# Two normalisations on ScalarE, the skip term on TensorE, a second half's softplus in wide operations, and a reordered start of a state loop

### What does this kernel compute?

```python
xz = jnp.einsum('bld,ed->ble', hidden_states, in_proj_w)
x, z = jnp.split(xz, 2, axis=-1)
...
x_conv = jnp.einsum('bldk,dk->bld', windows, conv_w) + conv_b
x_act = jax.nn.silu(x_conv)
x_dbl = jnp.einsum('bld,ed->ble', x_act, x_proj_w)
dt, Bc, Cc = jnp.split(x_dbl, [DT_RANK, DT_RANK + D_STATE], axis=-1)
dt = jax.nn.softplus(jnp.einsum('blr,dr->bld', dt, dt_proj_w) + dt_proj_b)
A = -jnp.exp(A_log)
def step(h, inp):
    dA = jnp.exp(dt_t[:, :, None] * A[None])
    dBx = dt_t[:, :, None] * B_t[:, None, :] * x_t[:, :, None]
    h = h * dA + dBx
    y = jnp.einsum('bdn,bn->bd', h, C_t)
    return (h, y)
...
y = ys.transpose(1, 0, 2) + x_act * D
y = y * jax.nn.silu(z)
return jnp.einsum('bld,md->blm', y, out_proj_w)
...
# around it: x = _layernorm(x + layer(x)), (x - m) / sqrt(v + eps)
```

### Which lines change?

The norms (1, 1) and (2, 0) are applied by ScalarE as `rstd * y + shift`, with epsilon, the sign and `shift` worked out by GpSimd; `D x` is added in PSUM by TensorE with a diagonal matrix that GpSimd prepares; the second half's softplus is taken in operations over all four groups at once. Ahead of the loop VectorE, not GpSimd, multiplies dt and x of the first half, one residual moves ahead of the dt additions, the wait for the sparsified FFN moves behind the absolute values and exponentials, and the statistics of the last four FFN tiles move into iteration 0. Not shown: places in memory (`late_e` is now four groups wide, over `taps`), new semaphores, one shared semaphore in place of two for the stored rows, and the two memsets of constants.

```diff
 LATE_X = [7, 8, 9, 11]
+BY_SCALAR = [(1, 1), (2, 0)]
 LAST = SCORES.index(score_jobs(len(PHASES) - 1)[0])
...
                 pool.wait_ge(stats_ready, n)
+                if (layer, h) in BY_SCALAR:
+                    nc.gpsimd.tensor_tensor(mv[:, tts, 1], mv[:, tts, 1], epsilon[:, :], ALU.add).then_inc(shift_ready, 1)
+                    nc.gpsimd.tensor_tensor(mv[:, tts, 0], mv[:, tts, 0], minus_one[:, :], ALU.mult).then_inc(shift_ready, 1)
+                    pool.wait_ge(shift_ready, 3 * BY_SCALAR.index((layer, h)) + 2)
                 nc.gpsimd.tensor_tensor(rstd[:, tts], mv[:, tts, 1], minus_half[:, tts], ALU.pow).then_inc(rstd_ready, 1)
+                if (layer, h) in BY_SCALAR:
+                    pool.wait_ge(rstd_ready, n)
+                    nc.gpsimd.tensor_tensor(shift[:, tts], mv[:, tts, 0], rstd[:, tts], ALU.mult).then_inc(shift_ready, 1)
...
             nc.gpsimd.memset(xd_rows[BC:2 * BC, :], 1.0).then_inc(ones_row, 1)
+            pool.wait_ge(ones_row, 1)
+            nc.gpsimd.tensor_tensor(skips[:, :, :], ident[:, :].unsqueeze(1).broadcast_to([P, KI, P]),
+                                    cols[:, COLS["skip"][0]:COLS["skip"][1]].unsqueeze(2).broadcast_to([P, KI, P]),
+                                    ALU.mult).then_inc(skips_ready, 1)
-            def times_x(h):
+            def times_x():
                 for k in range(KI):
-                    pool.wait_ge(dt_done, h * KI + k + 1)
-                    nc.gpsimd.tensor_tensor(dtx[:, k, h * TH:(h + 1) * TH], dt_[:, k, h * TH:(h + 1) * TH],
-                                            xa[:, k, h * TH:(h + 1) * TH], ALU.mult).then_inc(u_done, 1)
-                pool.wait_ge(u_done, (h + 1) * KI)
+                    pool.wait_ge(dt_done, KI + k + 1)
+                    nc.gpsimd.tensor_tensor(dtx[:, k, TH:T], dt_[:, k, TH:T], xa[:, k, TH:T], ALU.mult).then_inc(u_done, 1)
+                pool.wait_ge(u_done, NH * KI)
...
-            times_x(0)
+            pool.wait_ge(u_done, KI)
             state_input(0)
...
                 if i == NS - 2:
-                    times_x(1)
+                    times_x()
                 if i == NS + 6:
...
                 if h and n == 0:
-                    pe.wait_ge(y_part, h * KI)
+                    pe.wait_ge(ym_ready, h * KI)
                 for k in range(KI):
...
+            def skip_term(h):
+
+                pe.wait_ge(skips_ready, 1)
+                for k in range(KI):
+                    nc.tensor.matmul(ps[:, 4 + k, :], skips[:, k, :], xa[:, k, h * TH:(h + 1) * TH], start=False, stop=False)
+
             def mamba_out(tt):
...
                     pe.wait_ge(z_ready, NH * KI)
-                if tt >= TPH:
-                    pe.wait_ge(y_part, KI + 2)
                 for k in range(KI):
...
                     accumulate(i - 1)
+                if i % NS == NS - 1:
+                    skip_term(i // NS)
                 if 0 <= i - 1 < KI:
...
             def late_exp(k):
-                e = late_e[k % 2]
+                e = late_e[:, k, :]
                 act.wait_ge(dtp_ready, KI + k + 1)
-                if k >= 2:
-                    act.wait_ge(sp_d_used, k - 1)
                 nc.scalar.activation(e, ps[:, 0, :], ACT.Abs).then_inc(act_own, 1)
...
-            def softplus_ln(h, l, w):
+            def softplus_ln():
                 for k in range(KI):
-                    act.wait_ge(sp_w_ready, h * KI + k + 1)
-                    if h:
-                        act.wait_ge(sp_d_used, k + 1)
-                    nc.scalar.activation(l[:, k, :], w[:, k, :], ACT.Ln).then_inc(sp_ln, 1)
+                    act.wait_ge(sp_w_ready, k + 1)
+                    nc.scalar.activation(sp_l[:, k, :], sp_w[:, k, :], ACT.Ln).then_inc(sp_ln, 1)
+
+            def late_ln():
+                act.wait_ge(sp_d_used, 1)
+                nc.scalar.activation(late_w, late_w, ACT.Ln).then_inc(sp_ln, 1)
+
+            def normalise(layer, h):
+                act.wait_ge(shift_ready, 3 * BY_SCALAR.index((layer, h)) + 3)
+                for tt in range(h * TPH, (h + 1) * TPH):
+                    nc.scalar.activation(x_tok[:, tt, :], y_tok[:, tt, :], ACT.Identity, bias=shift[:, tt:tt + 1],
+                                         scale=rstd[:, tt:tt + 1]).then_inc(norm_ready, 1)
...
             take_rows(0)
-            act.wait_ge(kept_ready, NH * FB)
             for k in range(KI + 1):
...
                     softplus_exp(k - 1)
-            softplus_ln(0, sp_l, sp_w)
+            act.wait_ge(kept_ready, NH * FB)
+            softplus_ln()
...
                         spread_c(i)
+                    if KI * i + k == 3:
+                        normalise(1, 1)
+                    if KI * i + k == 4:
+                        features(1, 1)
                     if KI * i + k in LATE_X:
                         take_late_x(LATE_X.index(KI * i + k))
-                if i == 0:
-                    features(1, 1)
+                if i == NS + 7:
+                    normalise(2, 0)
                 if 0 <= i - 3 < KI:
...
                 if i == 13:
-                    softplus_ln(1, late_w, late_w)
+                    late_ln()
                 if 0 <= i - 13 < KI:
...
                     last = nc.vector.bn_aggr(mv[:, tt, :], stats[:, tt, :])
+                if (layer, h) in BY_SCALAR:
+                    last.then_inc(stats_ready, 1)
+                    return
                 link(last)
...
-            def late_softplus(k):
+            def late_softplus():
-                t = slice(TH, T)
-                dve.wait_ge(sp_w_ready, KI + k + 1)
-                link(nc.vector.scalar_tensor_tensor(out=late_e[k % 2], in0=late_w[:, k, :], scalar=-1.0, in1=late_e[k % 2],
-                                                    op0=ALU.add, op1=ALU.subtract))
-                nc.vector.tensor_tensor(dt_[:, k, t], dt_[:, k, t], late_e[k % 2], ALU.subtract).then_inc(sp_d_used, 1)
+                dve.wait_ge(sp_w_ready, NH * KI)
+                link(nc.vector.scalar_tensor_tensor(out=late_e, in0=late_w, scalar=-1.0, in1=late_e, op0=ALU.add, op1=ALU.subtract))
+                nc.vector.tensor_tensor(dt_[:, :, TH:T], dt_[:, :, TH:T], late_e, ALU.subtract).then_inc(sp_d_used, 1)
             def late_dt():
-                dve.wait_ge(sp_d_used, KI)
-                for k in range(KI):
-                    dve.wait_ge(sp_ln, KI + k + 1)
-                    nc.vector.tensor_tensor(dt_[:, k, TH:T], dt_[:, k, TH:T], late_w[:, k, :], ALU.add).then_inc(dt_done, 1)
+                dve.wait_ge(sp_d_used, 1)
+                dve.wait_ge(sp_ln, KI + 1)
+                nc.vector.tensor_tensor(dt_[:, :, TH:T], dt_[:, :, TH:T], late_w, ALU.add).then_inc(dt_done, KI)
...
                 softplus_first(k)
+            down_residual(TPH + 1)
             for k in range(KI):
                 softplus_last(k)
-            for tt in range(TPH + 1, NT):
+            for k in range(KI):
+                dve.wait_ge(dt_done, k + 1)
+                nc.vector.tensor_tensor(dtx[:, k, 0:TH], dt_[:, k, 0:TH], xa[:, k, 0:TH], ALU.mult).then_inc(u_done, 1)
+            for tt in range(TPH + 2, NT):
                 down_residual(tt)
-            statistics(1, 1)
             def gate_y(h):
...
                 dve.wait_ge(dBx_ready, 2 * (h + 1) * NS)
-                for k in range(KI + 1):
-                    if k < KI:
-                        if h:
-                            dve.wait_ge(y_last, k + 1)
-                        elif k == 0:
-                            dve.wait_ge(y_acc, NS)
-                            dve.wait_ge(y_acc_pool, NS)
-                        nc.vector.scalar_tensor_tensor(out=dtx[:, k, t], in0=xa[:, k, t], scalar=cc("skip", k),
-                                                       in1=ps[:, 4 + k, :], op0=ALU.mult, op1=ALU.add).then_inc(y_part, 1)
-                    if h and k == 1:
-                        dve.wait_ge(gates_ready, 1)
-                    if k:
-                        dve.wait_ge(y_part, h * KI + k)
-                        nc.vector.tensor_tensor(dtx[:, k - 1, t], dtx[:, k - 1, t], sz[:, k - 1, t], ALU.mult).then_inc(ym_ready, 1)
+                for k in range(KI):
+                    if h:
+                        dve.wait_ge(y_last, k + 1)
+                        if k == 0:
+                            dve.wait_ge(gates_ready, 1)
+                    elif k == 0:
+                        dve.wait_ge(y_acc, NS)
+                        dve.wait_ge(y_acc_pool, NS)
+                    nc.vector.tensor_tensor(dtx[:, k, t], ps[:, 4 + k, :], sz[:, k, t], ALU.mult).then_inc(ym_ready, 1)
...
                                                  h_last[:, k, n:n + 1] if h else 0.0, ALU.mult, ALU.add).then_inc(scanned, 1)
-                    if k == 1 and 0 <= i - 10 < KI:
-                        late_softplus(i - 10)
+                    if k == 1 and i == 0:
+                        statistics(1, 1)
+                    if k == 1 and i == 13:
```

(30 more changed lines are left out.)

### What does the profiler show before the change?

One profiled execution on the slowest core, in us unless ns is written; L12 is line 12 of the kernel. 1 busy time (PEld: TensorE's weight loads), 2 busy tenths in 40 slices (PEclk: granted clock), 3 DMA queues, 4 the chain that ended last, 5 costly groups with the idle time before them and its releaser, 6 DMA issues.

```text
span 721.7 us, 8140 instructions
## 1 busy us (share of the span) xinstructions
PE 592.9 (82%) x2534; PEld 313.7 (43%) x2534; DVE 521.3 (72%) x834; ACT 325.7 (45%) x612; POOL 292.8 (41%) x204
## 2 busy tenths in 40 slices
PE   5789999989998989929997776677577999899950
PEld 2455444435543743614432222342133677577740
DVE  1778978844446679788889999999999858233226
ACT  2315576657323134516576565244454442333313
POOL 1000000020200000396887668688886001677634
PEclk9979999999999999868999789798989999999985
DMA  4869200000200000121212113121321493333323
GB/s 157 213 174 268 100 2 3 2 2 1 95 1 0 1 0 5 45 67 59 84 63 91 59 45 109 53 85 60 97 86 36 134 269 115 95 103 100 99 92 135
DMA packets 25824, 57.80 MB, mean 80 GB/s; under 512 B 4179, under 2 KB 10067, under 8 KB 24276
## 3 DMA queue, kind: packets, MB, share of 16 engines
q1 hardware_dynamic: 20919, 46.95, 21.4%
q0 software_dynamic: 3232, 8.23, 3.7%
q10 hardware_dynamic: 1632, 2.10, 1.0%
HBM read 47.73 MB, written 9.44 MB: 79 GB/s over the span
## 4 chain that ended last, share of the span: by engine, by line
PE 45%; DVE 34%; issue 10%; ACT 5%; POOL 3%; DMA 2%; DVEq 0%; POOLq 0%; SPq 0%; ACTq 0%
DVE arena L1707 15%; PE ps L870 6%; PE ps L1126 5%; PE ps L786 5%; DVE arena L1479 4%; PE ps L771 4%; PE ps L1144 4%; PE ps L753 3%; PE ps L880 3%; PE ps L985 2%; PE ps L704 2%; PE ps L1046 1%; DVE x_tok L1518 1%; PE ps L888 1%; POOL arena L643 1%
## 5 line engine op out<-in xcount | busy, mean ns | idle before, releaser
L985 PE MATMUL ps<-arena,ident 128*128 128x512 f32 x256 | 135.5, 671 | 51.8 <-DVE arena L1720 39.0
L643 POOL TENSOR_TENSOR arena<-arena 128x1024 f32<-128x1024 f32 x64 | 151.6, 2388 | 14.9 <-DVE arena L1707 11.5
L1707 DVE TENSOR_TENSOR_SCAN arena<-ps,arena 128x512 f32<-128x512 f32 x128 | 150.2, 1232 | 2.9 <-ACT ps L1330 2.9
L1330 ACT ACTIVATE ps<-arena,cols 128x512 f32<-128x512 f32 x128 | 87.7, 688 | 111.2 <-DVE arena L1707 111.2
L1188 ACT ACTIVATE arena<-ps 128x512 f32<-128x512 f32 (+1 forms) x152 | 81.5, 577 | 65.8 <-PE ps L774 50.3
L985 PEld LDWEIGHTS ps<-arena,ident 128*128 128x128 f32 x256 | 51.8, 212 | 129.5 <-issue 56.7
L1479 DVE TENSOR_REDUCE arena<-ps 128x1 f32<-128x512 f32 (+3 forms) x152 | 91.1, 655 | 15.9 <-PE ps L756 8.6
L599 POOL DMA_DIRECT2D arena<-arena x8 | 4.7, 582 | 147.3 <-DVE arena L1474 147.3
L753 PE MATMUL ps<-arena 96*128 96x512 bf16 (+3 forms) x192 | 59.4, 346 | 4.6 <-DVE arena L1479 4.3
L870 PE MATMUL ps<-x_feat,arena 128*128 128x512 f32 x128 | 56.6, 594 | 3.2 <-DVE arena L1579 1.9
L1720 DVE TENSOR_TENSOR arena<-arena,ps 128x1536 f32<-128x1536 f32 x31 | 54.4, 1754 | 4.9 <-PE ps L985 4.0
(11 more groups left out here) (201 smaller groups left out, 956.7 us busy)
## 6 DMA issues: line engine op xcount, KB each, us to landing
arena<-bc_rows SPq DMA_DIRECT2D x64, 256.0 KB, 3.3
arena<-in_w_gu SPq DMA_DIRECT2D x4, 1408.0 KB
scratch<-arena SPq DMA_DIRECT2D x8, 384.0 KB, 3.4
arena<-scratch SPq DMA_DIRECT2D x16, 192.0 KB, 4.2
arena<-in_w_dn SPq DMA_DIRECT2D x4, 704.0 KB
arena<-scratch SPq DMA_DIRECT2D x16, 128.0 KB, 4.1
arena<-results SPq DMA_DIRECT2D x4, 512.0 KB, 5.1
x_feat<-in_x_feat ACTq DMA_DIRECT2D x4, 256.0 KB, 5.8
```

Source lines behind the costliest of these rows:

```text
L643: nc.gpsimd.tensor_tensor(dBx[:, i % 2, k:k + 2, :], dtx[:, k:k + 2, h * TH:(h + 1) * TH], b_of(i).unsqueeze(1).broadcast_to([P, 2, TH]), ...
L985: mm = nc.tensor.matmul(ps[:, 4 + k, :], ident[:, :], hc[:, i % 2, k, :], start=(n == 0), stop=(n == NS - 1))
L1330: nc.scalar.activation(ps[:, 2 + k % 2, :], dt_[:, k, h * TH:(h + 1) * TH], ACT.Exp, scale=a_neg[:, k, n:n + 1]).then_inc(dA_ready, 1)
L1707: nc.vector.tensor_tensor_scan(hs[:, i % 2, k, :], ps[:, 2 + k % 2, :], dBx[:, i % 2, k, :], h_last[:, k, n:n + 1] if h else 0.0, ALU.mult ...
```

### How fast was the old version?

| what | us |
|---|---|
| median of 3 runs | 722.88 |
| the profiled execution: time, span | 723.47, 721.7 |
| VectorE busy, whole span | 521.3 (72%) |
| TensorE busy, whole span | 592.9 (82%) |
| ScalarE, GpSimd busy | 325.7, 292.8 |
| stretch 400 to 450: TensorE, VectorE, ScalarE, GpSimd busy | 36.11, 49.70, 29.91, 37.65 |
| stretch 500 to 540: the same | 26.31, 39.79, 19.63, 34.92 |
| first recurrence of the loop, start | 311.88 |
| last recurrences of the loop, start and length of four | 556.40, 4.80 |
| four-element-wide GpSimd power of the norms (L612), mean | 1.067 |
| first gate: start, end | 451.69, 459.14 |
| last gate: start, end | 563.43, 568.47 |
| four additions of the second half's logarithms (L1633), from 430.23 | 4.72 |

### Did it help?

New time over old: 0.9707, so faster.

The changed kernel takes 701.08 us, the median of 4 runs (700.0 to 704.38), beside 722.64 us for the kernel before (722.25 to 723.7): a ratio of 0.9707, 95% interval 0.9672 to 0.9742, or 21.6 us less by the medians.

The account below looks back on a forecast made before the run. VectorE was taken as the limit in both halves of the state loop, except 326 to 366 us, where TensorE is full. Terms: 6 + 6.6 - 1.8 + 1 + 4.8 + 2.2 + 2 - 0.4 = 20.4 us, giving 702.5 us, range 695 to 712.

Parts of the forecast that it names:

- start: Ahead of the loop and first norm: late projection on TensorE about 6 us earlier; gain at 366 us 6, not 11.
- late softplus: Second half's softplus in the loop: four late steps costing 13.8 us become two wide operations of about 7.2 us.
- last addition of dt: Third wide operation in the loop: perhaps 3.7 us in place of 4.72, a gain of 1 us.
- first gate: First gate in the loop: falls from 7.45 us to 2.6, a gain of 4.8 us.
- last gate: Last gate, at the loop's end: gives 2 us.
- second norm: Second normalisation with its epsilon step: leaves VectorE with 1.88 + 0.4, a gain of 2.2 us.
- GpSimd's four small operations: At the first norm, ahead of ScalarE's four operations: about 1 us each.
- ScalarE's logarithm: Behind the wide softplus: logarithm, table loads and a gate copy follow instead of overlapping; 1.8 us given back.
- skip products: TensorE's eight lie in its idle time, though the last four may delay the last accumulation by 0.4 us.
- GpSimd starving VectorE in every iteration: Slower case: VectorE waits for inputs, 0.7 us for 32 iterations, giving 725 us; chance of slower 0.03.

### Why was the prediction right, and which of its steps were not?

The prediction was 702.5 us, range 695 to 712, and faster at 0.95; the kernel took 701.08 us. The total is right partly because errors cancelled. The forecast gain was 20.4 us; the medians are 21.6 us apart and the two traces 23.5. Beside the traces the terms were off by 3.9 us (start), 1.9 (late softplus), 1.3 (last addition of dt) and 0.3 (first gate) on the low side, and by 2.6 (last gate) and 0.2 (second norm) on the high side; the last 1.4 us, in the experts and the output, are within the spread between traces.

**The main cause.** Operations of VectorE whose tensor operands all lie in SBUF ran beside GpSimd's products of 2.4 us each and took turns with them, and the change took most of them out of that company. Two pairs of runs show it. With the norm (1, 1) back on VectorE, its four operations took 7.33 us and the kernel 707.28 us; with the same four operations there and GpSimd held until they were done, they took 1.36 us and the kernel 701.33, as fast as with the norm on ScalarE (701.08); the first two ran on different chips and are 4.4 us apart by their ratios to the kernel before. With the second half's softplus cut into narrow pairs, one in each of four iterations, the kernel took 709.42 us; with the same narrow pairs all in iteration 13 it took 700.76. By the two traces some 10 of the 23.5 us come from the loop's start, where this norm stood, and 9 from that softplus.

A plain addition of 128x512 elements lasts 0.69 us alone and 2.71 us when a product of GpSimd's runs, and in the changed kernel GpSimd's product was itself held by the wide VectorE operation and lasted 4.39 us in place of 2.36. The Trainium skill, page SBUF — State Buffer, section "Who interferes with whom", has the rule behind this: VectorE's second pair of ports is GpSimd's too, a VectorE instruction with two SBUF inputs contends for it with a GpSimd instruction that reads SBUF, one in a two-port mode contends with GpSimd as well, and whichever starts first blocks the other for the whole instruction. The traces agree for the additions, which have two SBUF inputs. In which mode the norm's operations ran, with one tensor input, no trace here shows.

**TensorE sets the stretch behind the start, so the gain there is that of its late projection: right in kind, too small in size.** The prediction had 6 us, the trace 10.2, and at iteration 8 still 9.9. It counted GpSimd's four small operations at about 1 us each, from the mean of the power operation. Only the power takes that (1.01 us); the addition and multiplication of 128x4 ahead of it and the multiplication behind took 0.20 us each, so the chain took 1.7 us (309.75 to 311.48) instead of 4. It also put the first recurrence at 308.3, and it came at 307.07. Two things ahead of it had been taken as fixed. The four additions of dt fell from 4.64 to 2.48 us once GpSimd's products of dt and x no longer ran beside them; with these products alone back on GpSimd the additions took 4.62 us and the first recurrence came 2.5 us later, though the kernel's median moved only 0.9 us, within the intervals. And TensorE's down projection, which the prediction let stay, ended at 305.79 in place of 308.97, since its last tile no longer waited for a residual; that step was not tested alone.

**Late softplus, 6.6 us less 1.8 for ScalarE's logarithm behind it: net 4.8, measured 6.7.** The wide pair took 6.83 us (7.2 forecast), but VectorE waited for ScalarE only 0.53 us, not 1.8. The stated means, wide operations, was not the cause: narrow ones in the same place did as well. Four of GpSimd's products were met before, one after.

**The last addition of dt: 1 us forecast, 2.3 measured.** It took 2.37 us, not 3.7, since GpSimd's next work needs its result and so doesn't run beside it. The four narrow additions before, each of which released a GpSimd product at its end, took 4.72.

**First gate 4.8 and second norm 2.2: measured 5.1, and 2.3 less a wait of 0.3.** About half of the first gate's gain was turn-taking again, which the forecast did not name: in the kernel before, the first gate took 7.45 us with GpSimd's products beside it, and the last gate, of the same operations with GpSimd idle, 5.04. The other half is the skip term's time, now on TensorE.

**Last gate, 2 us gained and at most 0.4 lost to the skip products: this step failed.** The gate did get shorter, but behind the last recurrences TensorE sets the pace: accumulation, shared experts' first products, output projection, without a gap. The gate's own length was worth nothing there, and the four skip products took 3.43 us of TensorE between the last two accumulations. The forecast had called TensorE's time there idle; of idle time there was 1.68 us, ahead of the accumulation of VectorE's last products. So 1.0 us was lost: the first residual behind the loop came 13.98 us after the start of the last recurrences, and before the change 12.95. With the last half's skip term back on VectorE it came after 12.94, and the kernel took 697.61 us.

**GpSimd starving VectorE in every iteration**, the way in which it could have ended slower, did not come about: VectorE waited for GpSimd 0.4 us in all from 300 to 550 us.

### What carries over to other kernels?

Where VectorE's SBUF operations take far longer than the same shape elsewhere, look at what GpSimd runs at that moment and count how many of its operations each one meets; gather such work where GpSimd waits for a result, or hold GpSimd while such work runs (2.5 us here), before moving work to a third engine. Work moved to an engine that is mostly idle is free only in the stretches where that engine isn't the one waited for: the skip term was worth moving for the first half, by the trace, and not for the second. Such work also makes that stretch depend on the other engine's clock. A price of a small operation is taken from the same operation, not from its neighbour.

### What did the runs show of the hardware that was not expected?

- GpSimd's 128x4 f32 addition and multiplications took 0.20 us each, and its power of the same shape 1.01 us.
- Four f32 128x256 operations with a scalar per partition took 1.36 us on VectorE with GpSimd quiet, 7.33 us with GpSimd's products beside them, and 2.08 us on ScalarE, which is slower than a quiet VectorE.
- Holding is mutual: GpSimd's 128x1024 product, 2.36 us alone, took 4.39 us when it was asked for behind the start of a VectorE operation of 2,048 elements with two SBUF inputs.
- TensorE's granted clock behind the last recurrences stayed at 1.00 in four of the eight traces and fell to 0.50, the lower of its two levels (1.2 GHz), for a time in the other four. TensorE had waited 2.4 to 2.6 us for VectorE before it fell; but it also stayed at 1.00 after waits of 2.81 us. With the skip products on TensorE the first residual came 13.98 us after the last recurrences where it stayed, and 15.7 us where it fell.
